# Adding expert results in DRAM by indirect DMA, into two per-token arrays in turn, in place of storing six rows a token

**Profiler page.** One profiled execution on the slowest core, in us unless ns is written; L12 is line 12 of the kernel. 1 busy time (PEld: TensorE's weight loads), 2 busy tenths in 40 slices (PEclk: granted clock), 3 DMA queues, 4 the chain that ended last, 5 costly groups with the idle time before them and its releaser, 6 DMA issues. The chain is left out here.

```text
span 1416.3 us, 24450 instructions
## 1 busy us (share of the span) xinstructions
PE 1116.8 (79%) x5291; PEld 642.4 (45%) x5292; DVE 824.6 (58%) x1920; ACT 628.9 (44%) x1512; POOL 772.7 (55%) x770
## 2 busy tenths in 40 slices
PE   5599579999999999974867677339999999999400
PEld 1355112333333333323534344228888878888300
DVE  4465489888888888405765554214444444444297
ACT  1345027676776776762443343014444444444200
POOL 0010026666666666761777777725555555555386
PEclk9799569999999999995786776769999999999755
DMA  6878969549449455014455544948544454454297
GB/s 143 171 258 301 162 88 107 91 64 121 70 69 132 63 75 92 2 60 146 167 200 190 183 176 178 273 113 286 153 149 147 149 154 146 150 150 138 104 419 308
DMA packets 126685, 217.61 MB, mean 154 GB/s; under 512 B 19929, under 2 KB 95280, under 8 KB 125508
## 3 DMA queue, kind: packets, MB, share of 16 engines
q1 hardware_dynamic: 100716, 160.48, 47.6%
q0 software_dynamic: 19968, 50.77, 9.9%
q10 hardware_dynamic: 5952, 5.79, 1.3%
HBM read 128.31 MB, written 92.84 MB: 156 GB/s over the span
## 5 line engine op out<-in xcount | busy, mean ns | idle before, releaser
L723 POOL TENSOR_TENSOR at_pr<-at_pr,near 128x436 f32<-128x436 f32 (+1 forms) x256 | 285.1, 1118 | 182.3 <-ACT at_pr L664 178.7
L594 DVE TENSOR_REDUCE at_nm<-at_s 128x1 f32<-128x512 f32 x512 | 321.0, 683 | 58.9 <-PE at_s L741 55.9
L664 ACT ACTIVATE at_pr<-at_st 128x512 f32<-128x512 f32 x512 | 271.8, 598 | 113.6 <-PE at_st L755 113.0
L1416 POOL DMA_INDIRECT y<-ex_y,ex_x x224 | 220.5, 984 | 182.1 <-issue 111.5
L1495 PE MATMUL ex_up<-weights,ex_xT 128*128 x896 | 235.0, 385 | 5.2 <-issue 5.2
L1029 POOL DMA_INDIRECT slots<-rt_rows,rt_slots x192 | 187.9, 978 | 75.5 <-issue 73.7
L741 PE MATMUL at_s<-ks,qs 96*128 96x512 bf16 x512 | 204.5, 405 | 30.5 <-PEq L229 16.4
L755 PE MATMUL at_st<-qs,ks 111*128 111x512 bf16 x512 | 192.0, 385 | 6.4 <-ACT at_pr L664 6.3
L1495 PEld LDWEIGHTS ex_up<-weights,ex_xT 128*128 128x128 f32 x896 | 167.6, 191 | 40.8 <-issue 19.6
L1459 DVE TENSOR_TENSOR ex_h<-ex_sg,ex_up 128x128 f32<-128x128 f32 x224 | 64.4, 288 | 205.7 <-ACT ex_sg L1437 203.0
L1437 ACT ACTIVATE ex_sg<-ex_up 128x128 f32<-128x128 f32 x224 | 62.2, 278 | 210.8 <-PE ex_up L1495 210.8
(11 more groups left out here) (159 smaller groups left out, 1280.8 us busy)
## 6 DMA issues: line engine op xcount, KB each, us to landing
ex_x<-slots SPq DMA_DIRECT2D x224, 130.0 KB, 2.1
yy<-y SPq DMA_DIRECT2D x8, 2304.0 KB, 23.3
parts<-pr_parts SPq DMA_DIRECT2D x8, 1536.0 KB, 5.7
qs<-parts SPq DMA_DIRECT2D x96, 128.0 KB, 7.2
ks<-parts SPq DMA_DIRECT2D x96, 128.0 KB, 7.8
weights<-in_experts SPq DMA_DIRECT2D x8, 1536.0 KB, 8.3
acc<-x SPq DMA_DIRECT2D x16, 512.0 KB, 4.2
yy<-y SPq DMA_DIRECT2D x8, 768.0 KB, 25.1
```

The source lines that it names most:

```text
L594: v.reduce_max(nm[:, j:j + 1], sp_[j % 3][:, :], X, negate=True).then_inc(c["mx"].sem, 1)
L664: s.activation(pr[k % 4][:, j, :], st_[m % 3][:, :], ACT.Exp).then_inc(c["ex"].sem, 1)
L723: g_.tensor_tensor(pr[k % 4][:, :, lo:hi], pr[k % 4][:, :, lo:hi], near[:, h:h + 2, at:at + hi - lo], ALU.mult).then_inc(c["mul"].sem, 1)
L1416: g.indirect_dma_start(sc["y"], bass.IndirectOffsetOnAxis(ap=x[u][:, E + 1:E + 2].bitcast(U32), axis=0), y[u % YR][:, :], None, bounds_che ...
```

**Starting point.**

- time, median of 3: 1420.77 us
- span of the profiled execution: 1416.3 us
- PE busy: 1116.8 us (79%)
- DVE busy: 824.6 us (58%)
- POOL busy: 772.7 us (55%)
- ACT busy: 628.9 us (44%)
- indirect stores of expert results (L1416): 224, 984 ns each on POOL
- combine's loads of the six rows (L1543): 25 MB, 23.3 us to landing (median of the larger ones)
- chain that ended last: 3% of the span in combine's loads, 2% in its additions on POOL

**Task.**

```python
xf = layernorm(x1).reshape(-1, 256)              # 4096 tokens
scores = sigmoid(xf @ gate_weight.T)             # 32 experts
topk_idx = ...                                   # 6 of 32, from the 4 best groups of 8
tw = 2.5 * scores[topk_idx] / sum(scores[topk_idx])
combine = zeros(T, 32).at[token, topk_idx].add(tw)
for each expert (gu, dn, c):                     # gu [256, 256], dn [256, 128]
    g, u = xf @ gu[:128].T, xf @ gu[128:].T
    routed += c[:, None] * (silu(g) * u @ dn.T)
out = x1 + routed + shared_expert(xf)
```

**Change tried.** There are now two arrays in DRAM, y0 and y1, with one row for each token (and 128 spare rows). Routing stores base straight into y0 and fills y1 with zeros. The expert block's indirect DMAs add their rows to the array instead of storing them, tile 0 to y0, tile 1 to y1, and so on in turn. Since two tiles may hold the same token, each DMA waits until the one two tiles before, to the same array, has landed. Rows that pad a tile go to the spare rows. The combine block is gone: at the end of the expert block SyncE loads y0 and y1, VectorE adds them, and ScalarE's queue stores the output.

```diff
+RA = 2
-NY = TOPK * B * S
+NY = B * S + P
...
-            y=dram("y", [NY, E], F32),
+            y=[dram(f"y{r}", [NY, E], F32) for r in range(RA)],
...
 # route
+        base_rows = sc["y"][0][0:B * S, :].rearrange("(n t p) e -> n p t e", t=TB, p=P)
...
+            sp.wait_ge(c["zero"], 1)
+            for r in range(1, RA):
+                sp.dma_start(sc["y"][r].rearrange("(g p) e -> p g e", p=P),
+                             empty[:, :].rearrange("p (o e) -> p o e", o=1).to_broadcast([P, NY // P, E])).then_inc(c["zeroed"], 16)
+            sp.dma_start(sc["y"][0][B * S:NY, :], empty[:, :]).then_inc(c["zeroed"], 16)
             loop(sp, body)
...
-            g.iota(dst[:, :, :], [[P * TOPK, TB], [1, TOPK]], base=0, channel_multiplier=TOPK).then_inc(init, 1)
+            g.iota(dst[:, :, :], [[P, TB], [0, TOPK]], base=0, channel_multiplier=1).then_inc(init, 1)
...
-            g.memset(padrow[:, E + 1:E + 2].bitcast(I32), 1 << 20).then_inc(c["padrow"], 1)
+            g.iota(padrow[:, E + 1:E + 2].bitcast(I32), [[0, 1]], base=B * S, channel_multiplier=1).then_inc(c["padrow"], 1)
...
 # experts, SyncE
+            for u in range(YR):
+                sp.wait_ge(c["y_out"][u].sem, c["y_out"][u].value(TILES // YR - 1))
+            for n in range(B):
+                for r in range(RA):
+                    sp.dma_start(sums[r][:, n, :, :], sum_rows[r][n]).then_inc(c["sum_in"][n], 16)
+            sp.wait_ge(c["out"], 16 * B)
 
         @block.gpsimd
         def _(g):
             def body(u, it, at, first, last):
                 g.wait_ge(step("y", u).sem, at("y", u))
+                if u >= RA or not first:
+                    g.wait_ge(step("y_out", u - RA).sem, at("y_out", u - RA))
                 stand_alone(g, passed)
-                g.indirect_dma_start(sc["y"], bass.IndirectOffsetOnAxis(ap=x[u][:, E + 1:E + 2].bitcast(U32), axis=0),
-                                     y[u % YR][:, :], None, bounds_check=NY - 1, oob_is_err=False).then_inc(step("y_out", u).sem, 16)
+                g.indirect_dma_start(sc["y"][u % RA], bass.IndirectOffsetOnAxis(ap=x[u][:, E + 1:E + 2].bitcast(U32), axis=0),
+                                     y[u % YR][:, :], None, bounds_check=NY - 1, oob_is_err=True,
+                                     compute_op=ALU.add).then_inc(step("y_out", u).sem, 16)
...
 # experts, ScalarE
+            for n in range(B):
+                s.wait_ge(c["sum"], (RA - 1) * (n + 1))
+                s.dma_start(out_rows[n], sums[0][:, n, :, :]).then_inc(c["out"], 16)
...
 # experts, VectorE
+            for n in range(B):
+                v.wait_ge(c["sum_in"][n], 16 * RA)
+                for r in range(1, RA):
+                    if r > 1:
+                        v.wait_ge(c["sum"], (RA - 1) * n + r - 1)
+                    v.tensor_tensor(sums[0][:, n, :, :], sums[0][:, n, :, :], sums[r][:, n, :, :], ALU.add).then_inc(c["sum"], 1)
...
-def combine(nc, a, sc, c, passed, acc, out):
...
```

More of the change, by code:

```diff
@@ L102, in build @@
             x1=dram("x1", [B, P, TB, E], F32),
-            base=dram("base", [B, P, TB, E], F32),
             slots=dram("slots", [PADS + P, ROWW], F32),
             tiletab=dram("tiletab", [2, P, 2], I32),
-            y=dram("y", [NY, E], F32),
+            y=[dram(f"y{r}", [NY, E], F32) for r in range(RA)],
         )
@@ L109, in build @@
         c1, c2 = project_counts(count, sem), attend_counts(count, sem)
-        c3, c4, c5 = route_counts(count, sem), expert_counts(count, sem), combine_counts(count, sem)
+        c3, c4 = route_counts(count, sem), expert_counts(count, sem)
         with ExitStack() as held:
@@ L124, in build @@
                 route(nc, a, sc, c3, passed, ident, tiles, acc, weights, c4["weights"])
-                experts(nc, a, sc, c4, passed, ident, tiles, weights, acc, c5["acc_in"])
-            combine(nc, a, sc, c5, passed, acc, out)
+                experts(nc, a, sc, c4, passed, ident, tiles, weights, acc, out)
 class Tables:
@@ L877, in route_counts @@
     return dict(
-        once=sem("rt_once"), init=sem("rt_init"), end=sem("rt_end"), pads=sem("rt_pads"), padrow=sem("rt_padrow"),
-        tab=sem("rt_tab"), tiles=sem("rt_tiles"), dummy=sem("rt_dummy"),
+        once=sem("rt_once"), init=sem("rt_init"), zero=sem("rt_zero"), end=sem("rt_end"), pads=sem("rt_pads"), padrow=sem("rt_padrow"),
+        tab=sem("rt_tab"), tiles=sem("rt_tiles"), dummy=sem("rt_dummy"), zeroed=sem("rt_zeroed"),
         x_in=[count(f"rt_x_in{u}", 16) for u in range(2)], base_in=[count(f"rt_base_in{u}", 16) for u in range(2)],
@@ L922, in route @@
         padrow, padidx = sb("padrow", [P, ROWW]), sb("padidx", [P, NE], I32)
+        empty = weights[:, NE * WE - E:NE * WE]
         ends, starts, ntile = sb("ends", [P, NE]), sb("starts", [P, NE]), sb("ntile", [P, NE])
@@ L965, in store_base @@
                 sp.wait_ge(c["base"].sem, c["base"].value(n))
-                sp.dma_start(sc["base"][bass.ds(n, 1)].rearrange("o p t e -> (o p) t e"), base[u][:, :, :]).then_inc(c["base_out"][u].sem, 16)
+                sp.dma_start(base_rows[bass.ds(n, 1)].rearrange("o p t e -> (o p) t e"), base[u][:, :, :]).then_inc(c["base_out"][u].sem, 16)
             def body(n, u, it, first, last):
@@ L978, in body @@
                 part = bass.ds(n * (NE // B * WE), NE // B * WE)
+                if last and u:
+                    sp.wait_ge(c["zeroed"], 16 * RA)
                 sp.dma_start(weights[:, part], a["experts"][:, part]).then_inc(weights_in, 16)
@@ L1001, in _ @@
             init = c["init"]
+            g.memset(empty[:, :], 0.0).then_inc(c["zero"], 1)
             g.memset(half[:, :], -0.5).then_inc(init, 1)
@@ L1141, in choose @@
                                              wgt[:, :, :].rearrange("p t (o e) -> p t o e", o=1).to_broadcast([P, TB, TOPK, NE]), ALU.mult),
-                     lambda: v.tensor_scalar(dst[:, :, :], dst[:, :, :], float(S * TOPK), None, ALU.add))
+                     lambda: v.tensor_scalar(dst[:, :, :], dst[:, :, :], float(S), None, ALU.add))
                 step(lambda: v.tensor_reduce(rows[u][:, :, :, E], hit[:, :, :, :], X, ALU.add))
@@ L1344, in expert_counts, with experts @@
         ht=each("ht"), hT=each("hT"), dn=each("dn"), y=each("y"),
+        sum_in=[sem(f"ex_sum_in{n}") for n in range(B)], sum=sem("ex_sum"), out=sem("ex_out"),
     )
-def experts(nc, a, sc, c, passed, ident, tiles, weights, acc, acc_in):
+def experts(nc, a, sc, c, passed, ident, tiles, weights, acc, out):
     with ExitStack() as es:
@@ L1359, in experts @@
         tp_, up_ = [b[:, 0:E].rearrange("p (c q) -> p c q", c=EC) for b in tp], [b[:, 0:2 * FI].rearrange("p (c i) -> p c i", c=2) for b in up]
+        sums = [acc] + [weights[:, r * B * TB * E:(r + 1) * B * TB * E].rearrange("p (n t e) -> p n t e", n=B, t=TB)
+                        for r in range(RA - 1)]
         block = es.enter_context(nc.Block())
+        sum_rows = [y_[0:B * S, :].rearrange("(n t p) e -> n p t e", t=TB, p=P) for y_ in sc["y"]]
+        out_rows = out.rearrange("(n t p) e -> n p t e", t=TB, p=P)
         U = XR
@@ L1402, in body @@
             def body(u, it, at, first, last):
-                if first and u < B:
-                    sp.dma_start(acc[:, u, :, :], sc["base"][u]).then_inc(acc_in, 16)
                 if not last:
@@ L1414, in body @@
                 g.wait_ge(step("y", u).sem, at("y", u))
+                if u >= RA or not first:
+                    g.wait_ge(step("y_out", u - RA).sem, at("y_out", u - RA))
                 stand_alone(g, passed)
-                g.indirect_dma_start(sc["y"], bass.IndirectOffsetOnAxis(ap=x[u][:, E + 1:E + 2].bitcast(U32), axis=0),
-                                     y[u % YR][:, :], None, bounds_check=NY - 1, oob_is_err=False).then_inc(step("y_out", u).sem, 16)
+                g.indirect_dma_start(sc["y"][u % RA], bass.IndirectOffsetOnAxis(ap=x[u][:, E + 1:E + 2].bitcast(U32), axis=0),
+                                     y[u % YR][:, :], None, bounds_check=NY - 1, oob_is_err=True,
+                                     compute_op=ALU.add).then_inc(step("y_out", u).sem, 16)
             loop(g, body)
-            for u in range(YR):
-                g.wait_ge(c["y_out"][u].sem, c["y_out"][u].value(TILES // YR - 1))
         @block.scalar
```

**Effect.** Slower: a run takes 7.5% more time than it did.

The kernel with the change takes 1525.12 us (median of 4 runs, 1524.18 to 1529.18), the one before 1419.83 us in the same comparison: a ratio of 1.0748, with a 95% interval of 1.0728 to 1.0767. It is 105 us slower. The two profiled spans, 1522.3 and 1416.3 us, differ by 106.0 us.

The account below looks back on a forecast made before the run. The prediction took TensorE to bound the old expert stage and the wait for landing additions to bound the new one: 106 us lost there against 44 us gained in the tail, giving 1480 us, between 1380 and 1565.

Parts of the forecast that it names:

- the expert block is bound by TensorE: Expert stage before the change: TensorE sets the pace, busy 213.95 of 220 us, with a store every 1.70 us on average.
- combine's reading a tail of its own after it: After the last store: 85 us go into reading six rows a token and adding them; the change removes most of it.
- a new tail of about 40 us: End of the kernel: 8.4 MB read and 4.2 MB written take 37 us, some 40 us with the start, saving about 44 us.
- The 338 GB/s: Tail: the old tail's memory rate, used to price the new tail's reads and writes at 37 us.
- zeroing the second array costs nearly nothing: Early routing block: filling the second array with 4.3 MB of zeros was expected to cost nearly nothing.
- the wait for the store two tiles before lies on the path: Expert block: each store waits until the one two before has landed; with additions two tiles take 4.35 us, 2.18 us each.
- a release takes 0.85 us: Expert block: GpSimd starts 0.85 us after the event that releases it, read from VectorE ending at 1110.56 us.
- a wait with plain stores would just miss the old pace: Expert block, without the addition: two tiles take at least 3.45 us, 1.73 us each.
- the addition's own cost: Expert block's indirect DMAs: adding takes an estimated 0.9 us more than a plain store's 2.6 us landing.
- A loss of 106 us: Expert block: 224 tiles take 487 us in place of 381 us, losing 106 us.
- The strongest way to the other side: Expert block: addition under 0.2 us and release quicker than 0.85 us keep TensorE's pace, giving 1377 us; faster overall had 0.31.
- The lower clock of TensorE: Expert block: TensorE idles between tiles and may be granted a lower clock; counted only in the upper bound, size not given.

**Why the prediction was right, and where it was mis-sized.**

The main cause of the 105 us: an adding indirect DMA lands 3.8 us after its start, only two may be under way since each waits for the one two tiles before, and GpSimd needs 0.87 us from a landing to the next start. Two tiles therefore take 4.67 us, and the expert block steps by 2.36 us where TensorE alone set 1.70 us. That loses 147.4 us, against 43.4 us won by the smaller tail. Either half alone does nothing of this size. With the wait kept and the addition taken out, the step was 1.75 us and the kernel took 1389.17 us, 2.2% less than before. With the addition kept and four arrays in place of two, so that the wait reaches back four tiles, the step was 1.86 us; with one array it was 4.63 us.

Point by point:

- That the expert block is bound by TensorE, and combine's reading a tail of its own after it, was right. The forecast was a new tail of about 40 us, and 44 us saved; it measured 41.7 us and 43.4 us. The 338 GB/s it was worked out with were a little high (303 GB/s in the new tail).
- That zeroing the second array costs nearly nothing was right: the first indirect DMA started 2.0 us later, and even these are not shown to be the zeroing, since a kernel with a single array, which zeroes only the 128 spare rows, started it 3.5 us later than the kernel before. With three arrays to zero, in the kernel with four, it started 16.8 us later than with the change.
- That the wait for the store two tiles before lies on the path, and that a release takes 0.85 us from the event to GpSimd's start, was right: 0.87 us in the rhythm of the kernel after. It was read from one pair of rows before, where a VectorE instruction was the releaser, and held for a DMA landing too.
- That a wait with plain stores would just miss the old pace, at 1.73 us a tile, was right: with the wait kept and the addition taken out, two tiles took 3.43 us in the median, 1.72 us each, against a forecast of 3.45 us. From first to last start it was 1.75 us a tile, and 11.3 us more in all.
- The mis-sized term is the addition's own cost, estimated at 0.9 us more to landing (its working gives 0.8 us). It measured 1.2 us (3.8 against 2.6 us), and GpSimd's preparation alone grew by 0.57 us (1.55 against 0.98 us). The estimate had taken only the transfer, half again as long, and left the preparation as it was. No row before priced an addition, so that it came within 0.3 us owes something to luck. A loss of 106 us was expected in the expert block and 147.4 us was measured, which is 41 of the 45 us between the forecast of 1480 us and the measured 1525 us. The missing 0.3 us of landing, shared by two tiles, makes some 33 us of them over 223 steps; most of the rest is steps longer than the rhythm's 2.33 us (2.36 us on average).
- The strongest way to the other side, an addition that costs under 0.2 us and a release quicker than 0.85 us, failed on both conditions (1.2 us and 0.87 us).
- The lower clock of TensorE, counted only in the upper bound, did not come: the granted clock was 0.98 of the 2.4 GHz level over the expert block, though TensorE idled between tiles. With one array in place of two TensorE idled longer, and the mean granted clock of the block was 0.74, between the two levels of 1.2 and 2.4 GHz; but there the wait set the step anyway.

Whether the wait could be dropped was not tried in any run here. The Trainium skill, "DMA: Bandwidth & Descriptors", section "Rules for kernel authors", says that an accumulating DMA reads its destination and writes it later, that another DMA's write which lands in between is lost, and that one has to wait for the earlier DMA's semaphore. The order here needs that wait because two tiles may hold rows for the same token.

**What to carry to other kernels.**

When independent stores become additions to shared rows, cost them as a chain: landing plus release, divided by how many may be under way, set against the pace of the stage. Read the release from an event to the issuing engine's next start in the trace, and count the engine's preparation into the landing. More targets in turn shorten the chain, but the next limit waits close behind (here GpSimd's 1.86 us an addition, still over TensorE's 1.70 us), and every further target must be zeroed and read back: four arrays took 1453.87 us, still more than the six separate rows.

**What the runs showed of the hardware.**

An adding indirect DMA of 128 rows of 1 KB costs more than its bytes at three places: 1.55 us of GpSimd's time in place of 0.98 us, 3.8 us to landing in place of 2.6 us, and more time on the DMA engines. The page's row of GpSimd's DMA queue (packets, MB, share of 16 engines' span) shows the last, first with the addition taken out and then in the kernel after:

```profile
q0 software_dynamic: 19968, 54.95, 10.9%
```

```profile
q0 software_dynamic: 41472, 54.95, 22.1%
```

The counted bytes are the same. The trace's packet records show what changed: 192 of the queue's 416 DMAs, the scatters of routing, have the same packets in both, but a tile's 128 rows went out in 32 packets of 4096 B when storing (0.17 us each in the mean) and in 128 packets of 1024 B when adding (0.14 us each). Over 16 engines that is 0.34 us a tile and 1.16 us. The queue's rows give the same difference: worked out by spans, 10.9% of 1388.1 us is 151 us and 22.1% of 1522.3 us is 336 us; the 185 us more, over 224 DMAs, are 0.83 us of all 16 engines for each. The DMA share of the expert block gives the same sum at each pace: 0.35 of 1033 us, 0.70 of 528 us and 0.87 of 415 us are all between 361 and 370 us, about 1.6 us a tile. As an estimate from these, the engines would have taken the additions and the input tiles together hardly faster than TensorE's 1.70 us a tile, even with a GpSimd that prepared them in no time. The landing changed little over that range, from 3.8 us at a share of 0.35 to 4.0 us at 0.87.
